# Attention block: where VectorE makes the cosine products of k and q

### What does this kernel compute?

```python
x_rot = jnp.concatenate([-x[..., d2:], x[..., :d2]], axis=-1)
return x * cos + x_rot * sin            # rope, on q and k
...
q = rope((x @ wq.T + bq).reshape(b, s, N_HEADS, D_K))
k = rope((x @ wk.T + bk).reshape(b, s, N_HEADS, D_K))
v = (x @ wv.T + bv).reshape(b, s, N_HEADS, D_K)
attn = jnp.einsum('bihd,bjhd->bhij', q, k) * scale
attn = jax.nn.softmax(jnp.where(causal, -jnp.inf, attn), axis=-1)
o = jnp.einsum('bhij,bjhd->bihd', attn, v)
return o.reshape(b, s, -1) @ wo.T + bo + residual
```

### Which lines change?

In VectorE's `step` the next head's second maximum moves up to stand right behind the third low part. The product of k (`turn_by(n + 2, 0)`) moves behind that maximum, and the product of q (`turn_by(n + 2, 1)`) behind the first normalisation. In the first batch the weight split now stands between them. No operation is added or removed.

```diff
                     core.dve_pT(dve, n, 0)
                     core.dve_pT(dve, n, 1)
-                    if left > 2:
-                        turn_by(n + 2, 0)
                     if left > 1:
                         core.dve_max(dve, n + 1, 0)
                     core.dve_pT(dve, n, 2)
+                    if left > 1:
+                        core.dve_max(dve, n + 1, 1)
                     if left > 2:
-                        turn_by(n + 2, 1)
+                        turn_by(n + 2, 0)
                     if first and tail is None:
                         split(n + 4, pair(4), u % 2)
                     if left > 1:
-                        core.dve_max(dve, n + 1, 1)
                         core.dve_norm(dve, n + 1, 0)
+                    if left > 2:
+                        turn_by(n + 2, 1)
                     if tail == H - 3 and not last:
                         x.dve(dve, b + 1)
```

### What does the profiler show before the change?

How to read it: one execution, slowest core, us unless ns; L and a number is a source line. 1 busy time by engine, 2 the same in 40 slices (tenths; PEclk the granted TensorE clock), 3 DMA queues, 4 the chain that set the end, 5 groups by cost and what they waited for, 6 DMA issues and landing times. The chain is left out here.

```text
span 2424.6 us, 38738 instructions
## 1 busy us (share of the span) xinstructions
PE 2184.3 (90%) x13254; PEld 1922.2 (79%) x13254; DVE 1701.9 (70%) x3559; ACT 1267.7 (52%) x2870; POOL 770.9 (32%) x709
## 2 busy tenths in 40 slices
PE   7999978999999997999889668889998998997796
PEld 6888767989898886888768657778887887886686
DVE  6544546878887886544578668878777777876785
ACT  4333245767676674333244345656665666664442
POOL 3100003323232223100034444445543454453344
PEclk9999878989999998999989879999999999999898
DMA  5000220000000002000100111111111221121001
GB/s 179 1 0 0 58 74 12 0 12 0 11 0 0 1 0 98 1 1 0 49 39 0 57 40 35 44 35 44 44 44 37 49 49 35 44 49 56 18 1 35
DMA packets 40391, 76.04 MB, mean 31 GB/s; under 512 B 12482, under 2 KB 19972, under 8 KB 37124
## 3 DMA queue, kind: packets, MB, share of 16 engines
q1 hardware_dynamic: 40260, 74.33, 10.8%
HBM read 34.99 MB, written 2.10 MB: 15 GB/s over the span
## 5 line engine op out<-in xcount | busy, mean ns | idle before, releaser
L1935 POOL TENSOR_TENSOR mha_swapped<-mha_swapped,mha_sin 128x512 f32<-128x512 f32 x128 | 184.9, 1451 | 392.5 <-DMA mha_swapped<-mha_raw 391.8
L512 ACT ACTIVATE moe_silu<-bank 128x512 f32<-128x512 f32 x112 | 67.1, 599 | 322.3 <-PE bank L63 322.3
L1035 ACT ACTIVATE mha_core_p<-bank,mha_core_neg_max 128x512 f32<-128x512 f32 (+3 forms) x256 | 133.4, 526 | 158.3 <-DVE mha_core_neg_max L1026 157.3
L593 DVE TENSOR_TENSOR moe_h<-moe_silu,bank 128x512 f32<-128x512 f32 x112 | 77.0, 687 | 197.9 <-ACT moe_silu L512 197.3
L1939 POOL TENSOR_TENSOR mha_raw<-mha_raw,mha_swapped 128x512 f32<-128x512 f32 x128 | 203.8, 1609 | 35.6 <-DVE mha_raw L1966 35.6
L61 PE MATMUL bank<-moe_xT_hi,moe_w_hi 128*128 128x512 f32 x448 | 180.1, 402 | 0.1
L62 PE MATMUL bank<-moe_xT_lo,moe_w_hi 128*128 128x512 f32 x448 | 179.1, 400 | 0.0
L63 PE MATMUL bank<-moe_xT_hi,moe_lo 128*128 128x512 f32 x448 | 177.7, 397 | 0.0
L1500 POOL TENSOR_TENSOR mla_q_sin<-mla_q,mla_sin 128x128 f32<-128x128 f32 x128 | 56.1, 459 | 359.4 <-ACT mla_q L1428 359.3
L1073 DVE TENSOR_TENSOR mla_core_pT_lo<-bank,mla_core_pT_hi 128x384 fp32r<-128x384 f32 (+1 forms) x192 | 114.9, 599 | 66.9 <-ACT mla_core_pT_hi L1067 66.4
L1035 ACT ACTIVATE mla_core_p<-bank,mla_core_neg_max 128x512 f32<-128x512 f32 (+3 forms) x256 | 134.2, 527 | 50.3 <-DVE mla_core_neg_max L1026 50.3
(11 more groups left out here) (310 smaller groups left out, 7728.8 us busy)
## 6 DMA issues: line engine op xcount, KB each, us to landing
mha_swapped<-mha_raw SPq DMA_DIRECT2D x256, 128.0 KB, 2.2
mha_nat_nat<-in_L_attn_pairs SPq DMA_DIRECT2D x8, 1024.0 KB, 9.5
moe_nat<-in_L_ffn_tiles SPq DMA_DIRECT2D x4, 1536.0 KB, 12.7
moe_nat<-in_L_ffn_tiles SPq DMA_DIRECT2D x4, 1152.0 KB, 9.6
mla_batch<-mla_down SPq DMA_DIRECT2D x4, 640.0 KB, 3.2
x<-in_L_attn_hidden_states SPq DMA_DIRECT2D x4, 512.0 KB, 7.5
mla_nat_o<-in_L_attn_w_o SPq DMA_DIRECT2D x1, 2048.0 KB, 10.6
ffn_nat_g<-in_L_ffn_w_gate SPq DMA_DIRECT2D x2, 1024.0 KB, 7.8
```

The lines of the kernel that those rows point to most:

```text
L593: dve.tensor_tensor(h[n % 2][:], silu[n % 2][:], u_bank[n % 2][:], ALU.mult).then_inc(s_h, 1)
L1035: last = act.activation(self.row(i), self.score(i), ACT.Exp, bias=self.neg_max[:, i:i + 1], scale=1.0, accum_out=self.sum[:, i:i + 1])
L1935: pool.tensor_tensor(swapped[:, i, :], swapped[:, i, :], sin[:], ALU.mult).then_inc(s_sin, 1)
```

### What were the times without the change?

| what | us |
|---|---|
| median of three runs | 2424.24 |
| the profiled execution, its own time | 2426.68 |
| its span in the trace | 2424.6 |
| TensorE busy | 2184.3 (90%) |
| VectorE busy | 1701.9 (70%) |
| ScalarE busy | 1267.7 (52%) |
| GpSimd busy | 770.9 (32%) |

### Faster or slower?

New time over old: 0.9899, so faster.

The changed kernel took 2397.77 us (median of four runs, 2397.15 to 2405.15), beside 2423.28 us for the kernel before (four runs, 2421.72 to 2430.02). The ratio is 0.9899, with a 95% interval of 0.9878 to 0.9920. On 2423.28 us that is 19.4 to 29.6 us less.

What follows compares the result with a forecast made beforehand. The prediction took TensorE to bound the kernel, idled once per head by the late low part. Saving 0.3 us on 58 of 64 heads, 17.4 us, gave 2407 us, range 2391 to 2425.

Steps and rivals of the forecast that it cites:

- The sum: Whole block: 0.3 us saved per head on 58 of 64 heads, 17.4 us; batch-boundary and first-batch heads counted as even.
- The late low part: TensorE, each head: matmuls stop about 0.33 us for the low part; moving the k product starts it about 0.85 us earlier.
- where VectorE had idled 0.62 us before the last maximum: VectorE, each head: the q product fills this idle time, so the last maximum should not move much.
- Batch 1 counted as even: First batch's heads, whose weight splits now stand ahead of the q product: no gain or loss counted.
- GpSimd's slack: GpSimd's two additions, 3.17 us together, start 0.8 to 1.0 us later; about 0.9 us of slack takes nearly all.
- The other side: Additions outrun slack, query parts 0.3 us late, 0.2 us more lost per head: 2437 us; slower by over 0.3%: 0.11.

Runs made afterwards that it cites:

- a choice of order by batch: Against the kernel before: only the q product moved in batch 1, only the k product moved from batch 2 on; 2387.27 us, ratio 0.9861.

### Why was the prediction right, and where it was not?

**The time.** 2407 us was forecast, with 2391 to 2425 as the range, and 2397.8 us was measured. The direction held, and the gain by medians was 25.5 us where 17.4 was forecast. Inside the second attention the traces show 20.4 us; the rest of what separates them lies in code that did not change. That the time came near is in good part luck, for most of the gain came from a place that was counted as nothing.

**The sum.** It took 0.3 us for each of 58 of the 64 heads, but counted the heads of batch 1 and those at batch boundaries as even. These two do not fit: without the 16 heads of batch 1 at most 48 are left, and 14.4 us. What batches 2 to 4 gave was 5.4 us, and batch 1 gave 13.4 us.

**The late low part.** The prediction said that TensorE stops in each head for the third low part of the probabilities, because VectorE makes the k product and a maximum ahead of it. This holds: matmuls were stopped for it 19.3 us in the second attention before and 5.6 us after, weight loads 45.6 us and 6.4 us. In the heads from batch 2 on, the third low part began 2.76 us behind the start of the first in the kernel before and 1.66 us behind it after (medians), so it moved up by 1.10 us where 0.85 was forecast. With the k product alone moved, to behind the third low part, the heads from batch 2 on fell from mostly 11.52 us to 10.98 and 11.24 us. The term was put at 0.30 us per head; its full worth was 0.40 us on average (19.0 us over 47 heads) and 0.54 us in the best heads.

**What was given back.** The q product was to go where VectorE had idled 0.62 us before the last maximum, so that this maximum would hardly move. This step failed. In the new order the k product releases GpSimd's addition just as VectorE begins the 512-wide normalisation, which then took 1.61 us where it had taken 0.67 (medians). The idle time was used up, and TensorE's matmuls were stopped 5.0 us for the output's low part (1640 to 2145 us) where they had been stopped 0.2, its weight loads 13.8 us where they had been 4.3. The head fell only to 11.26 us. With the normalisation put ahead of both products from batch 2 on it took 0.49 us, the heads were 10.95 and 11.27 us in turn, and the whole kernel 2387.9 us. Over 47 heads the normalisation's place cost 12.1 us (569.3 against 557.2), and left the whole change 5.4 us there.

**Batch 1 counted as even.** This was the larger miss, and it is the main cause of the measured outcome: batch 1 went from 227.9 to 214.5 us, 13.4 of the 18.8 us that the 63 head times gave. With the change made in batches 2 to 4 only, the kernel was only 0.16% faster than before. In batch 1 VectorE also splits weights (L1959), and TensorE stops for that split and for the output's low part behind it: 7.7 and 7.3 us in nine heads before, 4.1 and 5.6 us after, and those nine heads took 123.0 us before and 113.7 us after. The cause is VectorE's time. The kernel before made the q product and then the split while GpSimd worked through its sine product and additions, as in the head that begins at 1488.7 us:

```profile
1496.00 1.66 DVE L1966 TENSOR_TENSOR mha_raw<-mha_raw,mha_cos 128x512 f32<-128x512 f32 x1
1497.07 3.82 POOL L1939 TENSOR_TENSOR mha_raw<-mha_raw,mha_swapped 128x512 f32<-128x512 f32 x2
1497.58 2.18 DVE L1959 TENSOR_TENSOR mha_lo<-mha_nat_nat,mha_w_hi 128x896 fp32r<-128x896 f32 x1
```

In the changed kernel the second addition has to wait for a q product that comes behind the split and the normalisation. The split follows the k product at once, begins ahead of the first addition, and it is the addition that takes longer:

```profile
1496.52 0.68 DVE L1966 TENSOR_TENSOR mha_raw<-mha_raw,mha_cos 128x512 f32<-128x512 f32 x1
1497.12 1.09 DVE L1959 TENSOR_TENSOR mha_lo<-mha_nat_nat,mha_w_hi 128x896 fp32r<-128x896 f32 x1
1497.35 2.01 POOL L1939 TENSOR_TENSOR mha_raw<-mha_raw,mha_swapped 128x512 f32<-128x512 f32 x1 [2.00 <-DVE mha_raw L1966]
...
1498.31 1.32 DVE L1046 TENSOR_SCALAR mha_core_p<-mha_core_p,mha_core_inv 128x512 f32<-128x512 f32 x1
```

In the nine heads the splits fell from 19.5 to 10.8 us and the products from 17.6 to 13.5 us, while the 512-wide normalisations, which now meet the addition, rose from 5.9 to 11.9 us: 6.8 us less of VectorE in all. With the q product alone moved, to behind the split and the normalisation, that rise is avoided (6.0 us), the three together took 33.4 us instead of 43.0, and batch 1 took 212.1 us. In its trace too the split begins first and the addition takes longer:

```profile
1465.37 1.12 DVE L1959 TENSOR_TENSOR mha_lo<-mha_nat_nat,mha_w_hi 128x896 fp32r<-128x896 f32 x1
1465.51 2.13 POOL L1939 TENSOR_TENSOR mha_raw<-mha_raw,mha_swapped 128x512 f32<-128x512 f32 x1
```

An earlier second maximum is not enough for this: moved alone, ahead of the q product and the split, it left batch 1 at 227.2 us. ScalarE no longer waited for it, but split, products and 512-wide normalisations together took 44.0 us of VectorE in the nine heads, and TensorE stopped as long as before (8.3 and 7.6 us).

**GpSimd's slack.** The prediction said that the additions start 0.8 to 1.0 us later and that 0.9 us of slack takes this. The slack held: ScalarE's wait for them at the query's high part stayed small (1.6 us in all before, 1.1 us after). In the heads from batch 2 on, counted again from the start of the first low part (medians), the first addition began only 0.4 us later (3.34 us, then 3.72), the second 1.0 us later (5.04, then 6.04), and the second ended 0.8 us later (6.51, then 7.32). They also became shorter, 1368 ns on average after 1609.

**The other side.** The feared way to a slower kernel, additions that outrun their slack, did not happen. There is another way: with only the second maximum moved, to right behind the third low part, the kernel is 1.67% slower. The q product and the normalisation each run into an addition, and the later head grows from 11.52 to 12.32 us.

### What carries over to other kernels?

When an instruction is moved, look at what it releases on another engine, and what its own engine does at that moment: here a k product just ahead of a normalisation made it 0.94 us longer in a typical head from batch 2 on (1.61 us after 0.67). One order of the same steps was 1.7% slower than the old one, and a choice of order by batch was 1.4% faster. A duration that varies between instructions of one shape (0.49, 0.67 and 1.61 us) can hold a wait that the trace shows as busy time; take the price from the shortest, and ask what ran beside the longest. Stages of a loop that carry extra work need a sum of their own, for the gain of a reordering can lie there.

### What did the runs show of the hardware?

In these traces three of VectorE's instructions that read and write SBUF and GpSimd's products and additions, which do so too, hold each other up, and the time of the wait is recorded inside the duration. Over the eight traces, a 512-wide normalisation took 0.49 us where no product or addition of GpSimd's was running when it began, a cosine product 0.68 us and a 128x896 split 1.08 us. Where one was already running, each ended at a fixed distance behind the end of GpSimd's instruction, however long that had still to run: the normalisation 0.28 to 0.29 us behind it (317 instructions), the split 0.95 us (58), the product 0.54 to 0.56 us (503). That is what a wait for the end of the whole GpSimd instruction looks like, and not a slower pace beside it. The other way round, an addition of 1.29 us took 2.01 us when a split had begun 0.23 us ahead of it. Maxima that read a bank took 0.74 us for the same two tiles in each of the heads shown, whatever GpSimd did.

The Trainium skill, "SBUF — State Buffer", section "Who interferes with whom", states that the port pair shared by VectorE and GpSimd is held for a whole instruction and that "Issue order, not op shape, decides who blocks." The traces agree for the split: the one of 1.12 us began 0.14 us ahead of an addition that then took 2.13 us, and the one of 2.18 us began when additions were already running. For the normalisation of 1.61 us the order can't be read from the starts: the addition's recorded start is 0.04 us behind its own. But the normalisation ended 0.28 us behind the addition, and the addition took about its shortest time, 1.29 us, so it was VectorE that waited. That it is the port which does this was not isolated by a run here; the runs show the times and the order.
